# Node turns one group later, and a new order of loads and stores on SyncE in the attention stage

## What was changed

TensorE's `group(i)` turns the nodes of pair i - 1 instead of pair i, one group after VectorE has repeated them. In SyncE's list for attention, `loadQ` moves from 0.819 to 0.100 of its slot, so it stands ahead of that slot's `store`; `masks` moves from -0.355 to 0.950, 1.305 slots later; and a block's `out` moves from 13.716 to 14.900, 1.184 slots later. Around an output store the order becomes: `loadE 30, loadQ 30, store 30, loadE 31, masks 30, loadQ 31, store 31, out 0, loadE 32, load 2, loadQ 32, store 32`. No instruction is added or removed.

```diff
--- before.py
+++ after.py
@@ -1465,7 +1465,7 @@
                         pe.wait_ge(got[t % RING0], 16 * (t // RING0 + 1))
                         ins = nc.tensor.matmul(psG[at:at + WG, 0:D], oh[:, i % 3, t % TP, :], hg[:, t % RING0, :], start=(t <= second), stop=(t >= tiles(i)[-1] - 1))
                     ins.then_inc(s.summed, 1)
-                    for n in pair(i):
+                    for n in pair(i - 1):
                         turn_nodes(n)
 
                 def wait_for(what, b, e):
@@ -1708,7 +1708,7 @@
     "PE": (("sums", -0.271), ("feat", -0.236), ("cols", -0.027), ("turnS", 0.247), ("carry", 0.444), ("turnR", 0.580), ("ends", 0.830), ("ques", 0.900)),
     "DVE": (("carry", -0.498), ("add", -0.280), ("sub", -0.216), ("rows", -0.102), ("halves", 0.049), ("weigh", 0.145), ("max0", 0.160), ("scan", 0.184), ("max1", 0.229), ("mul", 0.311), ("back", 0.449), ("red", 0.629)),
     "ACT": (("odd", -0.123), ("exp", 0.044), ("pw", 0.245), ("feat", 0.502), ("scale", 1.507)),
-    "SP": (("masks", -0.355), ("loadE", -0.087), ("store", 0.737), ("loadQ", 0.819)),
+    "SP": (("loadE", -0.087), ("loadQ", 0.100), ("store", 0.737), ("masks", 0.950)),
 }
 BLOCK1 = {
     "PE": (("att", 0, -0.093), ("wo", 0, 0.425), ("turnN", 0, 1.334), ("f", 0, 2.377), ("f", 1, 2.442), ("f", 2, 2.513), ("y", 0, 2.976),
@@ -1724,7 +1724,7 @@
            ("f", 4, 4.051), ("f", 5, 4.446), ("f", 6, 4.671), ("f", 7, 4.807), ("norm", 0, 5.842), ("turnX", 0, 6.240), ("A", 0, 6.392),
            ("logits", 0, 6.493), ("A", 1, 6.679), ("mix", 0, 7.018), ("A", 2, 7.410), ("A", 3, 7.513), ("A", 4, 7.995), ("A", 5, 8.629),
            ("A", 6, 9.874), ("A", 7, 13.995)),
-    "SP": (("out", 0, 13.716),),
+    "SP": (("out", 0, 14.900),),
 }
```

## The program it belongs to

```python
x = x + L0_gnn(layernorm(x), src, dst, edge_type)   # per edge: row (src, type) of x @ W[type], summed by dst
x = x + L0_ffn(layernorm(x))                        # 6 experts of 3 matmuls, the 2 best of a router
x = x + L1_gnn(layernorm(x), edge_attr, edge_weight, src, dst)
x = x + L1_ffn(layernorm(x))                        # 8 experts of 2 matmuls, the 2 best of a router
```

## Where the time went without the edit

| | us |
|---|---|
| median of three runs | 1708.01 |
| lowest and highest run | 1704.74, 1708.64 |
| the profiled execution | 1704.32 |
| its span, first to last instruction | 1702.5 |
| PE busy | 1493.9 (88%) |
| DVE busy | 1028.5 (60%) |
| POOL busy | 772.0 (45%) |
| ACT busy | 615.0 (36%) |
| mean granted PE clock | 0.916 |

### Its profile

How to read it: one execution, slowest core, us unless ns; L and a number is a source line. 1 busy time by engine, 2 the same in 40 slices (tenths; PEclk the granted TensorE clock), 3 DMA queues, 4 the chain that set the end, 5 groups by cost and what they waited for, 6 DMA issues and landing times. The chain is left out here.

```text
span 1702.5 us, 23723 instructions
## 1 busy us (share of the span) xinstructions
PE 1493.9 (88%) x6795; PEld 1012.1 (59%) x6795; DVE 1028.5 (60%) x2542; ACT 615.0 (36%) x1534; POOL 772.0 (45%) x738
## 2 busy tenths in 40 slices
PE   5999767999999999997357799898988989899995
PEld 2554313665666777776233467666766767677684
DVE  5533243345445555545388788788888879787332
ACT  3111002233234343443122345354544444455341
POOL 1100375646755777500478646473745556440000
PEclk9999757999999999999555799999999999999998
DMA  8447455546756665621688966565656566541000
GB/s 255 165 172 245 142 155 146 137 121 190 212 172 174 177 187 174 174 67 47 183 239 240 278 193 172 159 190 148 194 146 188 164 175 172 169 135 41 28 7 8
DMA packets 191573, 270.06 MB, mean 159 GB/s; under 512 B 28296, under 2 KB 156036, under 8 KB 188868
## 3 DMA queue, kind: packets, MB, share of 16 engines
q1 hardware_dynamic: 148419, 144.77, 27.4%
q0 software_dynamic: 43008, 123.61, 26.1%
HBM read 196.22 MB, written 72.06 MB: 158 GB/s over the span
## 5 line engine op out<-in xcount | busy, mean ns | idle before, releaser
L1890 POOL DMA_INDIRECT att_kv<-table_kv,g_srcI x314 | 362.8, 1155 | 242.5 <-issue 180.1
L1149 POOL DMA_INDIRECT ex_hg<-table_h,z_idx x314 | 313.4, 998 | 164.0 <-issue 86.5
L2414 PE MATMUL att_psR<-att_t,g_mw 128*128 128x256 f32 (+1 forms) x640 | 160.0, 397 | 0.1
L2441 PE MATMUL att_psR<-g_mw,att_h 128*128 128x256 f32 x640 | 157.6, 391 | 1.0 <-ACT att_h L2259 1.0
L751 PE MATMUL tab_psH<-e_u,tab_xT 128*128 128x512 f32 x320 | 143.6, 603 | 3.3 <-DVE e_u L532 3.3
L1882 POOL DMA_DIRECT2D table_o<-att_part x59 | 54.2, 918 | 194.6 <-DVE att_part L2009 128.1
L2414 PEld LDWEIGHTS att_psR<-att_t,g_mw 128*128 128x128 f32 x640 | 124.8, 205 | 17.7 <-issue 1.6
L1466 PE MATMUL ex_psG<-ex_hg,ex_oh 128*42 128x256 f32 x628 | 131.6, 424 | 4.1 <-issue 2.4
L2441 PEld LDWEIGHTS att_psR<-g_mw,att_h 128*128 128x128 f32 x640 | 121.4, 195 | 21.4 <-ACT att_h L2259 4.3
L1387 ACT ACTIVATE ex_h<-ex_psH,g_cols 128x256 f32<-128x256 f32 (+1 forms) x240 | 97.2, 464 | 95.3 <-PE ex_psH L1488 94.6
L2301 PE MATMUL att_psG<-att_kv,att_oh 128*42 128x264 f32 x628 | 108.3, 428 | 10.5 <-DVE att_kv L1997 9.7
(11 more groups left out here) (308 smaller groups left out, 2535.6 us busy)
## 6 DMA issues: line engine op xcount, KB each, us to landing
table_h<-tab_hs SPq DMA_DIRECT2D x20, 1024.0 KB, 4.1
att_eft<-in_eft SPq DMA_DIRECT2D x158, 64.0 KB
ex_db<-table_dst SPq DMA_DIRECT2D x79, 126.0 KB
table_ohT<-ex_ohT SPq DMA_DIRECT2D x79, 126.0 KB
att_ohT<-table_ohT SPq DMA_DIRECT2D x79, 126.0 KB
table_oh<-ex_oh SPq DMA_DIRECT2D x79, 84.0 KB
att_oh<-table_oh SPq DMA_DIRECT2D x79, 84.0 KB
table_kv<-ex_qkv SPq DMA_DIRECT2D x10, 512.0 KB, 4.8
```

Source lines behind the costliest of these rows:

```text
L1149: nc.gpsimd.indirect_dma_start(hg[:, t % RING0, :], None, d.h[:, :], bass.IndirectOffsetOnAxis(ap=g.idx0[:, t:t + 1], axis=0)).then_inc(go ...
L1890: nc.gpsimd.indirect_dma_start(kv[:, t % (RINGC * TP), H:H + 2 * D], None, d.kv[:, :], bass.IndirectOffsetOnAxis(ap=g.srcI[:, t:t + 1], ax ...
L2414: ins = nc.tensor.matmul(out[:, c * CB:c * CB + used(b)], g.mw1[:, e, k, c * P:(c + 1) * P], t3[:, k, 0:used(b)], start=(k == 0), stop=(k ...
L2441: ins = nc.tensor.matmul(out[:, q * D:(q + 1) * D], h1[:, n % 3, k, q * P:(q + 1) * P], g.mw2[:, e, k, :], start=(k == 0), stop=(k == DK - 1))
```

## Expected

TensorE was taken to bound the kernel except at the start of attention, where gathers and bandwidth bind. Gains of 13.0 + 30.4 + 2.8 = 46.2 us gave 1658.1 or 1661.8, stated as 1660; range 1645 to 1683.

## Measured

Faster: a run takes 2.2% less time than it did.

The changed kernel takes 1667.0 us (median; 1662.5 to 1675.1) against 1704.9 us for the one before on the same chip: a ratio of 0.9776, with a 95% interval from 0.9754 to 0.9797, or 38 us less. The profiled execution took 1665.8 us (span 1664.3), against 1704.3 (span 1702.5).

A forecast was written before the change was run, and what follows sets the result against it.

The forecast's parts named there:

- What bounds the kernel: TensorE's own work from 280 to 770 us and after 1000; gathers and bandwidth from 830 to 1000.
- Part one: First ten groups: nodes turned one group later bring the first block's turn from 275.06 to 262.0, 13.0 us gained.
- The step that gathers bind next: First groups: with the turns moved, gathers at 1.294 us each set the pace, 5.18 us for four.
- Part two: Attention's output store 1.18 slots later: the wait for late edge features goes, 6 x 5.06 = 30.4 us gained.
- in both cases ahead of the gate: Behind an output: TensorE's features, queries and one layer end between 1080.1 and 1082.2, before the gate is ready at 1082.27.
- the gate sets it: Gates' turn: the gain is the same at either clock; TensorE waits up to 2.2 us and starts near 1082.5.
- What the later store costs: Next block's mix (L2093): the store lands at 1079.3, the mix starts at 1084.5; 5 us of cover, so no cost.
- rival (c): At L2093 the output store lands after the mix wants it: about 1715 us; chance 0.05, of which 0.01 within the band.
- Part three: SyncE's list, query rows ahead of the store, masks behind all: 1.0 us before 1000 and 1.8 behind, 2.8 us gained.
- (a): Half the gain: removed waits return as the gate's chain on VectorE slips; some 1683 us; chance 0.22 together with (d).
- (b): More gain: before 1000 the features' waits lie on the path, half of 25.2 us on top; 1648 us; chance 0.13.
- (d): First groups: the moved turns were covered anyway, so no gain from them; 1673 us; chance 0.22 together with (a).

The follow-up runs named there:

- the longer filling: The changed kernel with five matmuls whose result nothing reads ahead of the gate's wait and two ahead of gateT's: 1658.8 us, ratio 0.9712.
- the shorter: The changed kernel with three matmuls whose result nothing reads ahead of the gate's wait and one ahead of gateT's: 1658.1 us, ratio 0.9701.
- the pair of filled kernels: The changed kernel with three and one unread matmuls in the gate's and gateT's waits: 1658.1 us; the same with query rows back behind the store: 1655.0 us.

## Looking back

### Why the prediction came out as it did

The forecast was 1660 us, a gain of 46; measured were 1667 and 38.

**What bounds the kernel:** held. **That the gain comes from three places:** two of them gave it. Part one and the six late features hold 32.6 of the 38.2 us in the table of five events (12.3 and 20.3), where the sum had 43.4 for them. Another 6.3 us lie at the start (1.7) and at the start of attention (4.6), where the sum had 1.0, and the larger of the two is no more than scatter. So it is in part luck that the two traces differ by an amount within the forecast's 38 to 54 us, and the median lies at the edge of it.

**Part one, 13.0 us.** Step by step: ninth halves at 246.8, measured 245.68 (with the whole trace 1.66 us early, so 7.0 us of the 7.6); tenth halves at 257.0, measured 256.49; first block's turn at 262.0, measured 261.28. Net of the early start that is 12.1 us, and alone the part measured 10 (6 to 15). The step that gathers bind next held. They took a little longer than before: from the eighth to the thirty-sixth 37.5 us (202.38 to 239.84) instead of 36.2, and the halves are (245.68 - 202.05) / 8 = 5.45 us apart, where 5.2 was the estimate.

**Part two, 30.4 us.** The turn of the gates was to come 5.06 us earlier in a block, and came 5.1: from a mean of 13.58 us behind L2179 to 8.47. The wait for the gate, up to 2.2 us by the estimate, is 1.33. (The 16 us at which SyncE stood each time is a mean over nine outputs with one wait of 32.9; over the six it is 76.9 / 6 = 12.8 us, still more than the features were late.) The step that failed is the next one, that what the turn gains, the block gains: "in both cases ahead of the gate" and "the gate sets it" priced the stretch up to the turn and took the stretch behind it as given. Of the 30.4 us, 20.3 arrived. The turn to next output grew from 64.4 to 66.1 us, 1.7 a block. The 4.65 to 5.39 us from the gate to its turn in the earlier trace rows contained about 2 us of slow work (14 us in the kernel before with its wait filled), and that slowness was not removed with the wait: it fell behind the next one, of 1.33 us, where TensorE bounds and nothing covers it. Filling that wait took most of it away: with the clock at 1.00 the stretch behind the turn is 64.7 us with the longer filling and 65.0 with the shorter, 1.1 to 1.4 of the 1.7 us back. Up to 0.5 us a block more may be the query rows' place, by the pair of filled kernels.

I had used the Trainium skill's rule (TensorE: Matmul & The Clock Gate, What's actually happening), that activity releases the throttle, to say that each removed wait gives the slow work behind it back. The trace disagrees with that use of it: the removed wait left a shorter one, 1.33 us and 0.54 close behind, and slow matmuls followed that. The Trainium skill (the same page, HAM oscillation) describes a kernel that falls back to the slow clock once in every tile because of its DMA wait; rows of this case show such a thing once a block, in most blocks, behind waits on VectorE as well.

**What the later store costs, nothing:** held. It went out 2.1 us behind L2179 and the mix found it landed; the cover was 5.8 us where 5 were counted, and the run with the store moved further showed its first wait, 1.32 us, as far beyond that as it should. The block load behind it, which was to land 2.6 us later, cost SyncE little more: it waited 29.7 us in 7 for its landing behind 1000, before 26.0 in 8, so 1.0 us longer each. The waiting price of rival (c) was too high.

**Part three, 2.8 us.** As a term on top of the other two it measured nothing (0.9779 and 0.9776). The 1.0 before 1000 is far below the 5 us by which that stretch differs between executions of the same code. The 1.8 behind it cannot be seen either. Alone it is worth 15 us, which the prediction did not say, because it never priced the parts apart: the late features have two causes in SyncE's list, and either move treats them.

**The rivals.** (a) foresaw that part of the gain in the six blocks would come back as other time, but as 2.5 us left of 5 where 3.4 were left, and with the wrong cause: the gate's chain did not slip (8.47 us in every block), most of it was slow work. (b) got little support: TensorE's waits for features between 800 and 1000 us fell from 25.2 to 14.7 us, and the stretch to the first output by 4.6 us, which is within scatter. (d) was settled by the turns alone.

### What to carry to other kernels

Where an engine's clock falls behind its waits, a wait costs itself and the slow work behind it, and shortening it can leave the second part standing. Price a removed wait in both stretches, up to the next event and behind it, and look at what wait comes next on TensorE; if it cannot be removed, work that nothing reads kept the clock up here, both where it was about as long as the wait and where it was longer, and was worth 8 us (0.5%) or more, a third to a half of it at waits that the change had not made. When several moves in an in-order queue treat the same late load, measure each alone and all together: gains of 10, 25 and 15 us made 38.

### What the runs showed of the hardware

**The low clock follows a wait of little more than a microsecond, but not each time.** With the same waits (1.33 us for the gate, 0.54 for gateT) the changed kernel's fourth block had the clock at 1.00 and 73.7 us, and its neighbours 0.98 and 74.2 and 75.4; with the output store alone two blocks of six escaped. With both waits filled, 18 of 18 blocks in three traces stayed at 1.00, and in the kernel before 6 of 6 with the wait for the features filled. Why a block escapes stays open.

**The low clock is a cost of its own that moves.** It stood ahead of the gates' turn before, behind it after, and behind the wait for VectorE when the gate's wait was covered: 3.07, 2.97 and 3.60 us for eight records of one form that take 1.89 at the full clock.

**The start of attention varies by 5 us between executions with identical code** (198.1 and 203.2 us to the twenty-first group's halves); a term of a few us there cannot be read from one profile.
